# Cross-attention on one core: mixing packed two heads at a time, half of it moved into the next batch, and the softmax division on VectorE

### Which function is being tuned?

```python
qh = (q @ wq + bq).reshape(bs, -1, N_HEAD, D_K).transpose(0, 2, 1, 3)
kh = (k @ wk).reshape(bs, -1, N_HEAD, D_K).transpose(0, 2, 1, 3)
vh = (v @ wv + bv).reshape(bs, -1, N_HEAD, D_K).transpose(0, 2, 1, 3)
attn = jnp.einsum('bhqd,bhkd->bhqk', qh, kh) / temperature
m0 = mask[:, None, :, :] == 0
attn = jax.nn.softmax(jnp.where(m0, -jnp.inf, attn), axis=-1)
attn = jnp.where(m0, 0.0, attn)
out = jnp.einsum('bhqk,bhkd->bhqd', attn, vh)
out = out.transpose(0, 2, 1, 3).reshape(bs, -1, D_MODEL)
return out @ wf + bf
```

### What was edited?

Mixing now takes two heads at a time: the high and the low part of their values stand side by side in one 128-column tile (`v_both`), and the high and the low part of their probabilities in one 256-column tile (`pt_both`), so one matmul makes all the products of the parts, each in its own block of PSUM. ScalarE copies one block out (`mixed_copied`) and VectorE adds three blocks up (`mixed`). Banks 2 and 3 of the mixing (`A2-`, `A3-`, `X2-`, `X3-`) run in the next batch. The multiplication by the reciprocal goes from GpSimd to VectorE, just behind the reciprocal. The context is split in two halves (`C0`, `C1`). The bias of the values is added where the attended rows are split, and one mask buffer is left of two. All three lists have a new order. The diff, cut:

```diff
-ATTENTION = ["K0", "K1", "O", "S0", "K2", "S1", "S2", "K3", "S3", "T0", "S4", "V0", "T1", "S5", "S6", "T2", "V1",
-             "T3", "V2", "S7", "T4", "T5", "V3", "T6", "T7", "A0", "A1", "A2", "A3"]
-ATTENTION_DVE = ["AT", "K0", "O", "M0", "K1", "R0", "M1", "M2", "K2", "R1", "M3", "M4", "R2", "K3", "T0", "R3", "T1",
-                 "M5", "V0", "R4", "M6", "R5", "T2", "T3", "V1", "M7", "R6", "T4", "T5", "R7", "V2", "V3", "T6", "T7",
-                 "C", "Q", "X0", "X1"]
-ATTENTION_ACT = ["AT", "K0", "K1", "E0", "K2", "E1", "E2", "K3", "E3", "T0", "E4", "T1", "V0", "Q", "E5", "T2", "T3",
-                 "V1", "E6", "T4", "T5", "E7", "V2", "V3", "T6", "T7", "C"]
+ATTENTION = ["K0", "A2-", "K1", "S0", "S1", "A3-", "K2", "S2", "K3", "S3", "T0", "V0", "S4", "O", "S5", "V1", "T1",
+             "T2", "S6", "S7", "V2", "T3", "T4", "V3", "T5", "T6", "A0", "A1", "T7"]
+ATTENTION_DVE = ["K0", "X2-", "M0", "K1", "X3-", "R0", "M1", "M2", "K2", "R1", "L", "M3", "R2", "K3", "T0", "R3",
+                 "M4", "O", "M5", "V0", "R4", "T1", "V1", "M6", "T2", "M7", "R5", "R6", "T3", "R7", "V2", "T4", "V3",
+                 "Q", "T5", "C0", "X0", "T6", "C1", "T7", "X1"]
+ATTENTION_ACT = ["K0", "X2-", "K1", "X3-", "E0", "K2", "E1", "H", "E2", "K3", "T0", "E3", "Q", "V0", "E4", "T1",
+                 "V1", "T2", "E5", "E6", "T3", "E7", "V2", "T4", "V3", "T5", "C0", "T6", "X0", "C1", "T7", "X1"]
...
-            v_hi, v_lo = sa("v_hi", [P, C, D], F32R), sa("v_lo", [P, C, D], F32R)
-            pt_hi, pt_lo = sa("pt_hi", [P, PAIRS, C, P], F32R), sa("pt_lo", [P, PAIRS, C, P], F32R)
+            v_both = sa("v_both", [P, C, PAIRS, 2, 64], F32R)
+            pt_both = sa("pt_both", [P, 2, PAIRS, C, P], F32R)
...
-            mask_add = sa("mask_add", [P, 2, KEYS], F32)
+            mask_add = sa("mask_add", [P, KEYS], F32)
             aT = sa("aT", [P, C, P], F32)
+            partly = sa("partly", [64, 2, 256], F32)
...
-                for j in range(PAIRS):
-                    pool.wait_ge(r_done, b * 8 + j + 1)
-                    nc.gpsimd.tensor_tensor(probs[:, j % 4, :], probs[:, j % 4, :], row_inv[:, j:j + 1].to_broadcast([P, KEYS]),
-                                            ALU.mult).then_inc(p_done, 1)
-                pool.wait_ge(p_done, b * 8 + PAIRS)
...
-            def context(b):
+            def context(b, half):
                 act.wait_ge(ctx_in, (b + 1) * 16)
                 if not at_start(b):
                     act.wait_ge(kv_mm, b * 8)
-                nc.scalar.activation(ctx_hi[:, :, :], ctx_raw[:, :, :], ACT.Copy).then_inc(ctx_hi_done, 1)
+                cs = slice(2 * half, 2 * half + 2)
+                nc.scalar.activation(ctx_hi[:, cs, :], ctx_raw[:, cs, :], ACT.Copy).then_inc(ctx_hi_done, 1)
...
+            def mixed_copied(b, bank):
+                act.wait_ge(a_mm, b * 4 + bank + 1)
+                if not (isinstance(b, int) and b == 0 and bank < 2):
+                    act.wait_ge(a_out, b * 8 + bank * 2 - 2)
+                nc.scalar.activation(partly[:, bank % 2, :].rearrange("p (g n) -> p g n", g=2),
+                                     mix[bank % 2][0:64, :].rearrange("p (g l n) -> p g l n", g=2, l=2)[:, :, 1, :],
+                                     ACT.Copy).then_inc(a_copied, 1)
+
+            def attended_high(b):
+                act.wait_ge(a_out, b * 8)
+                for c in range(C):
+                    last = nc.scalar.activation(aT_hi[:, c, :], aT[:, c, :], ACT.Identity, bias=bv_col[:, c:c + 1])
+                last.then_inc(at_hi, 1)
...
                         act.wait_ge(kv_mm, b * 8 + u + 1)
                         if what == "V":
-                            nc.scalar.activation(v_hi[:, j, :], proj[u % 2][:, :], ACT.Copy).then_inc(kv_hi, 2)
+                            nc.scalar.activation(v_both[:, j, :, 0, :], proj[u % 2][:, :].rearrange("p (j n) -> p j n", n=64),
+                                                 ACT.Copy).then_inc(kv_hi, 2)
...
+            mixed_copied(B - 1, 2)
+            mixed_copied(B - 1, 3)
+            attended_high(B)
...
-                dve.wait_ge(ctx_hi_done, b + 1)
-                rest(ctx_lo[:, :, :], ctx_raw[:, :, :], ctx_hi[:, :, :]).then_inc(ctx_lo_done, 1)
+            def context(b, half):
+                cs = slice(2 * half, 2 * half + 2)
+                dve.wait_ge(ctx_hi_done, b * 2 + half + 1)
+                rest(ctx_lo[:, cs, :], ctx_raw[:, cs, :], ctx_hi[:, cs, :]).then_inc(ctx_lo_done, 1)
...
                         nc.vector.reciprocal(row_inv[:, j:j + 1], row_sum[:, j:j + 1]).then_inc(r_done, 1)
+                        dve.wait_ge(r_done, b * 8 + j + 1)
+                        nc.vector.tensor_scalar(probs[:, j % 4, :], probs[:, j % 4, :], row_inv[:, j:j + 1], None,
+                                                ALU.mult).then_inc(p_done, 1)
...
-            def mixed(b, par, pairbank):
-
-                if at_start(b):
+            def mixed(b, par, bank):
+
+                if at_start(b) and bank == 0:
                     dve.wait_ge(bf_added, NT)
-                dve.wait_ge(a_mm, b * 2 + pairbank + 1)
-                groups = slice(2 * pairbank, 2 * pairbank + 2)
-                got = mix[pairbank][:, :].rearrange("p (g n) -> p g n", g=2)
-                for h in range(4):
-                    rows = slice(32 * h, 32 * h + 32)
-                    last = nc.vector.tensor_tensor(
-                        aT[rows, groups, SEQ * par:SEQ * par + SEQ], got[rows, :, SEQ * h:SEQ * h + SEQ],
-                        bv_col[rows, groups].unsqueeze(2).to_broadcast([32, 2, SEQ]), ALU.add)
-                last.then_inc(a_out, 1)
+                groups, rows = slice(bank // 2 * 2, bank // 2 * 2 + 2), [64 * (bank % 2) + DK * h for h in range(2)]
+                got = mix[bank % 2][:, :].rearrange("p (g l h n) -> p g l h n", g=2, l=2, h=2)
+                dve.wait_ge(a_copied, b * 4 + bank + 1)
+                sums = partly[:, bank % 2, :].rearrange("p (g h n) -> p g h n", g=2, h=2)
+                nc.vector.tensor_tensor(sums, got[0:64, :, 0, :, :], sums, ALU.add).then_inc(a_part, 1)
+                dve.wait_ge(a_part, b * 4 + bank + 1)
+                for h in range(2):
+                    low = got[64 + DK * h:64 + DK * h + DK]
+                    nc.vector.tensor_tensor(aT[rows[h]:rows[h] + DK, groups, SEQ * par:SEQ * par + SEQ], low[:, :, 0, h, :],
+                                            sums[DK * h:DK * h + DK, :, h, :], ALU.add).then_inc(a_out, 1)
+
+            def attended_rest(tile):
+                dve.wait_ge(at_hi, tile + 1)
+                for c in range(C):
+                    last = nc.vector.scalar_tensor_tensor(aT_lo[:, c, :], aT[:, c, :], bv_col[:, c:c + 1],
+                                                          aT_hi[:, c, :].bitcast(F32), ALU.add, ALU.subtract)
+                last.then_inc(at_lo, 1)
...
+            mixed(B - 1, 1, 2)
+            mixed(B - 1, 1, 3)
+            attended_rest(NT - 1)
...
+            def mixing(b, first, bank):
+
+                if bank == 0:
+                    pe.wait_ge(kv_lo, b * 8 + 8)
+                if not (first and bank < 2):
+                    pe.wait_ge(a_out, b * 8 + 2 * bank - 2)
+                for n, m in enumerate((4 * (bank // 2) + bank % 2, 4 * (bank // 2) + bank % 2 + 2)):
+                    pe.wait_ge(pt_lo_done, b * 8 + m + 1)
+                    for kt in range(C):
+                        last = pe.matmul(mix[bank % 2][:, 256 * n:256 * n + 256],
+                                         v_both[:, kt, m, :, :].rearrange("p l n -> p (l n)"), pt_both[:, :, m, kt, :],
+                                         start=kt == 0, stop=kt == C - 1)
+                last.then_inc(a_mm, 1)
...
+                            if u == 0 and c % 2 == 0:
+                                pe.wait_ge(ctx_lo_done, b * 2 + 1 + c // 2)
...
-                    elif what == "A":
-                        if j == 0:
-                            pe.wait_ge(kv_lo, b * 8 + 8)
-                        if not first and j % 2 == 0:
-                            pe.wait_ge(a_out, b * 2 - 1 + j // 2)
-                        pe.wait_ge(pt_lo_done, b * 8 + 2 * j + 2)
-                        for kt in range(C):
-                            last = split_matmul(mix[j // 2][:, 256 * (j % 2):256 * (j % 2) + 256],
-                                                v_hi[:, kt, P * j:P * j + P], v_lo[:, kt, P * j:P * j + P],
-                                                pt_hi[:, 2 * j:2 * j + 2, kt, :], pt_lo[:, 2 * j:2 * j + 2, kt, :],
-                                                kt == 0, kt == C - 1)
-                        if j % 2:
-                            last.then_inc(a_mm, 1)
+                    elif what == "A" and not (late and first):
+                        mixing(b - late, first, j)
...
+            mixing(B - 1, False, 2)
+            mixing(B - 1, False, 3)
```

(72 more changed lines are left out.)

### What does the profiler show before the change?

The page is one execution under the profiler, slowest core; times in us unless marked ns, Lnnn a source line. Parts: engine busy times, 40 slices in busy tenths (PEclk is TensorE's granted clock), DMA queues, the critical chain, the costliest instruction groups (busy, mean ns, idle before and its releaser), DMA issues.

```text
span 1225.2 us, 18226 instructions
## 1 busy us (share of the span) xinstructions
PE 1100.6 (90%) x5716; PEld 937.3 (77%) x5717; DVE 810.5 (66%) x1491; ACT 564.2 (46%) x988; POOL 308.9 (25%) x308
## 2 busy tenths in 40 slices
PE   4899999999999999999997789961999999999991
PEld 3688888888888888888876778851788888888881
DVE  5566666676666766666775998957366666466544
ACT  3567555566555665556644232222144444343420
POOL 2533222332223332223322322233011011111100
PEclk9899999999999999999998878865999999999996
DMA  6110111100111101111004100053335565256006
GB/s 258 43 40 6 44 43 43 43 8 35 43 43 43 43 0 43 43 43 43 0 1 146 61 9 0 9 198 107 125 122 214 185 218 214 111 179 232 33 20 223
DMA packets 19443, 101.40 MB, mean 83 GB/s; under 512 B 3344, under 2 KB 3344, under 8 KB 12240
## 3 DMA queue, kind: packets, MB, share of 16 engines
q1 hardware_dynamic: 16288, 90.74, 20.7%
q0 software_dynamic: 3120, 10.23, 2.5%
HBM read 91.78 MB, written 9.18 MB: 82 GB/s over the span
## 4 chain that ended last, share of the span: by engine, by line
PE 78%; DVE 13%; issue 3%; ACT 2%; DMA 2%; POOL 0%; DVEq 0%; SPq 0%; ACTq 0%; POOLq 0%
PE proj L1234 10%; PE proj L1235 10%; PE proj L1236 10%; PE turn L1311 3%; PE gate L1234 3%; PE gate L1235 3%; PE gate L1236 3%; PE up L1236 3%; PE mix L1234 3%; PE up L1235 3%; PE up L1234 3%; PE y_ps L1234 3%; PE y_ps L1236 3%; PE y_ps L1235 3%; PE score L1301 3%
## 5 line engine op out<-in xcount | busy, mean ns | idle before, releaser
L421 POOL TENSOR_TENSOR soft<-soft,row_inv 128x512 f32<-128x512 f32 x128 | 133.2, 1041 | 408.6 <-DVE row_inv L877 408.6
L780 DVE TENSOR_TENSOR w_lo<-w_raw,w_hi 128x2048 fp32r<-128x2048 f32 x46 | 104.0, 2290 | 44.2 <-ACT w_hi L714 38.9
L621 ACT ACTIVATE keys<-proj 64x512 fp32r<-64x512 f32 x128 | 75.8, 592 | 116.3 <-PE proj L1236 114.7
L780 DVE TENSOR_TENSOR keys<-proj,keys 64x512 fp32r<-64x512 f32 x128 | 88.1, 688 | 44.6 <-ACT keys L621 42.2
L714 ACT ACTIVATE w_hi<-w_raw 128x2048 fp32r<-128x2048 f32 x48 | 90.0, 1910 | 51.2 <-PE y_ps L1236 29.3
L626 ACT ACTIVATE soft<-soft,neg_max 128x512 f32<-128x512 f32 x128 | 92.4, 722 | 38.1 <-DVE neg_max L867 35.9
L1234 PE MATMUL proj<-wv_hi,ctx_hi 128*128 128x512 f32 x256 | 104.5, 408 | 0.0
L1234 PE MATMUL proj<-ctx_hi,wk_hi 128*128 128x512 f32 x256 | 100.9, 394 | 0.9 <-ACT qT L598 0.9
L1235 PE MATMUL proj<-ctx_lo,wk_hi 128*128 128x512 f32 x256 | 100.6, 393 | 0.0
L1236 PE MATMUL proj<-wv_hi,ctx_lo 128*128 128x512 f32 x256 | 100.4, 392 | 0.0
L1235 PE MATMUL proj<-wv_lo,ctx_hi 128*128 128x512 f32 x256 | 100.4, 392 | 0.0
(11 more groups left out here) (259 smaller groups left out, 2948.1 us busy)
## 6 DMA issues: line engine op xcount, KB each, us to landing
w_raw<-in_gate_up SPq DMA_DIRECT2D x16, 2048.0 KB, 7.6
ctx_raw<-in_ctxT SPq DMA_DIRECT2D x16, 1024.0 KB, 5.2
w_raw<-in_down SPq DMA_DIRECT2D x16, 1024.0 KB, 4.8
mask_raw<-in_mask SPq DMA_DIRECT2D x32, 128.0 KB, 5.1
w_raw<-results SPq DMA_DIRECT2D x8, 512.0 KB, 7.3
resid<-in_x SPq DMA_DIRECT2D x2, 1024.0 KB, 7.7
l_raw<-in_wk SPq DMA_DIRECT2D x2, 1024.0 KB, 5.9
normed_rows<-xn SPq DMA_DIRECT2D x8, 256.0 KB, 6.6
```

Of the source, the lines that this page charges most:

```text
L421: nc.gpsimd.tensor_tensor(probs[:, j % 4, :], probs[:, j % 4, :], row_inv[:, j:j + 1].to_broadcast([P, KEYS]), ALU.mult).then_inc(p_done, 1)
L621: nc.scalar.activation(keys[own, j, half, :], proj[u % 2][own, :], ACT.Copy).then_inc(kv_hi, 1)
L780: return nc.vector.tensor_tensor(out_lo, whole, hi.bitcast(F32), ALU.subtract)
```

### How long did it take before?

| | before |
|---|---|
| median of 3 runs | 1226.77 us |
| profiled execution, its own time | 1226.94 us |
| its span | 1225.2 us |
| TensorE busy | 1100.6 us (90%) |
| VectorE busy | 810.5 us (66%) |
| ScalarE busy | 564.2 us (46%) |
| GpSimd busy | 308.9 us (25%) |
| mean granted TensorE clock | 0.945 |

### Did it help?

Run time went down by 1.5%.

The changed kernel takes 1208.17 us (median of 4 runs, 1206.57 to 1209.4) beside 1226.5 us for the kernel before: ratio 0.9849, 95% interval 0.9832 to 0.9866. That is 18.3 us less, where 28.8 us had been forecast.

The account below looks back on a forecast made before the run. TensorE was taken to bound the attention (78.2 of 80 us busy). At most 2.7 us a batch gained, less 0.9 us lost at the context, gave 1.8 us x 16 = 29 us: 1198 us, range 1178 to 1222.

Parts of the forecast that it names:

- The mixing's saving: TensorE's mixing: 32 packed matmuls in place of 48, at 0.121 us each, 1.9 us less a batch.
- The wait for the last values: TensorE ahead of the mixing: the 0.79 us wait should mostly go, as transposes now stand in between.
- The context's split giving back 0.9 us a batch: Next keys waiting for the split context, with less mixing to hide behind: an estimated 0.9 us a batch lost.
- VectorE's work of about 31 us a batch: VectorE in the attention: from 25.5 to about 31 us, in a batch of about 35 us, leaving little slack.
- eight multiplications: Added on VectorE per batch: eight at the mask step's 0.42 us, 3.4 us.
- The attended rows: Added on VectorE per batch: about 0.5 us for the attended rows in four pieces.
- The slower outcome that the forecast named: VectorE, waiting in order for ScalarE, stretches the batch to about 38.5 us, ending at 1243 us; slower: 0.13.
- GpSimd's release giving nothing by itself: GpSimd, freed of the multiplication by the reciprocal: claimed to gain nothing by itself.
- At most 43 us of gain: TensorE's path: upper limit from fewer mixing matmuls and the lost wait, 2.7 us a batch, 43 us in all.

### Why the forecast had the direction and the mechanism, and a gain that was too large

The kernel was forecast to fall from 1226.8 to 1198 us and fell to 1208.17 us (ratio 0.9849, 0.9832 to 0.9866). The main cause of the gain: packed mixing puts 32 matmuls a batch on TensorE's path where there were 48, and TensorE is what bounds the attention. With 16 such matmuls a batch put back into the changed kernel it took 1238.67 us, 30.5 us more, 1.91 us for each of 16 batches. Of that saving, a new stall of 1.0 us at each batch boundary, where the next keys wait for the second half of the context, takes half back: with that stall alone removed, by the order of two lists, the kernel took 1192.81 us, 15.4 us less. (Such differences are good to about 1 us.)

- **The mixing's saving, 1.9 us a batch: right.** It was read as 48 matmuls in 5.82 us, 0.121 us each, so 1.9 us for 16, and putting 16 back cost 1.91 us a batch.
- **The wait for the last values, 0.79 us a batch, "should mostly go": wrong, and this step made the gain too large.** The reason given was that transposes now stand between the last values and the mixing. They had stood there before: eight transposes, then 1.82 us from their start to the first mixing matmul, in both kernels. The stall of 1.0 us stayed. The 0.79 us x 16 = 12.6 us of this step are more than the 10.5 us by which the forecast gain of 28.8 us exceeds the measured 18.3 us.
- **The same step had a second fault: it treated two waits of one chain as two terms.** Behind the last value product comes VectorE's low part of it, then, without a gap, the next steps in its list down to the second half of the context. When three mixing matmuls were let past the wait for the last values, the stall there shrank by about 0.4 us, but the kernel took 1208.09 us, no less: the wait inside the next keys grew by as much. With the context's two halves put together first, the same edit brought 6.6 us (1192.81 to 1186.25 us). So starting the mixing earlier brings nothing in the changed kernel while the context comes no earlier. What filling the stall with transposes that weren't there before would have brought, no run shows: making the last values one set of transposes earlier added a new wait of 1.5 us, and the kernel took 1215.74 us.
- **The context's split giving back 0.9 us a batch: right in place, and in size too.** TensorE stalls 0.89 us at the second half of the context, behind the takeout of the mixture and a transposed part on VectorE, and loses 0.11 us more at the next matmul; removing the stall brought 1.03 us for each of 15 boundaries. The forecast had argued the place, but had set the size without adding it up, so that the size fits is partly luck.
- **VectorE's work of about 31 us a batch: right (31.0 us), and not the limit.** The total hides an error: eight multiplications took 4.3 us, not 3.4 us. The attended rows added about 0.2 us where 0.5 us was set; what made up for the rest is not shown, so the total came out partly by luck. With the multiplication given back to GpSimd, VectorE's busy time fell from 68.3 to 59.5 of 80 us and the kernel took 1206.66 us, within the range of the changed kernel's runs. The slower outcome that the forecast named, a VectorE that stretches the batch, didn't come, and with both waits shortened TensorE was listed as busy for 239.66 of 240 us with VectorE at 89%.
- **GpSimd's release giving nothing by itself: right as far as the same run shows**, in which the multiplication moved as a whole, off GpSimd and onto VectorE, is worth nothing.
- **The range, 1178 to 1222 us, was wider than its own terms.** At most 43 us of gain would have given 1184 us, so nothing in the sum leads to the lower end.

The sum with the measured terms is 1.91 us for the mixing less 1.0 us for the context, and 0.2 us for a wait of the scores for the keys, 0.38 us in every second batch before, which no longer shows in the waits: 1.1 us a batch, 18 us in all. The measured gain is 18.3 us, but that fit is partly luck: a batch got shorter by 1.22 us, so 0.1 us a batch is not accounted for, and about 1.2 us is lost again at the attention's end.

The Trainium skill's page "Perfetto Trace Analysis" (Optimization Strategy) advises to look for gaps on the engine being optimised and to find what blocks it; it adds that the same gap repeated "can mean there isn't enough SBUF/PSUM for the next tile". The two gaps of about 1.0 us here repeat in every batch, and each was followed back to the step of VectorE that ends it; no buffer had to be added, as a new order of VectorE's and ScalarE's lists removed one of them (1192.81 us).

### What carries over to other kernels?

When an engine's in-order list feeds several waits of the critical engine, follow the chain from the last product they share: waits behind one another on it don't add up, and letting the engine past the first only lengthens the second. Before counting a wait as gone, check what stood in front of it in the old trace, not only what stands there in the new order. A high busy share of the feeding engine didn't tell here what held the kernel: at 85% the place of one 1.2 us step was worth 15 us, and taking an eighth of that engine's work away was worth nothing.

### What did the runs show of the hardware that was not expected?

The multiplication on VectorE takes 0.487 us as a rule, but 15 of the 128 took 0.81 to 0.95 us. They are those that start while GpSimd is splitting the next batch's queries (3.14 us a batch). VectorE's and GpSimd's timelines at one of them, kernel after:

```profile
294.58 0.95 DVE L897 TENSOR_SCALAR soft<-soft,row_inv 128x512 f32<-128x512 f32 x1
295.46 0.15 DVE L895 RECIPROCAL row_inv<-row_sum 128x1 f32<-128x1 f32 x1
295.64 0.49 DVE L897 TENSOR_SCALAR soft<-soft,row_inv 128x512 f32<-128x512 f32 x1
```

```profile
292.10 3.15 POOL L417 TENSOR_TENSOR qbd_lo<-qT,qbd_hi 32x256 fp32r<-32x256 f32 x4 [34.51 <-PE score L1347]
```

The first ends at 295.53 us, 0.28 us after GpSimd's last piece (295.25 us), and so do the other fourteen, each 0.28 or 0.29 us after it; the next, with GpSimd idle, takes 0.49 us. The Trainium skill's page "SBUF — State Buffer" (Who interferes with whom) says that a VectorE operation such as `tensor_scalar` in a mode that uses both ports contends with GpSimd for a shared pair of ports, and that the later one blocks until the earlier is done; the trace agrees that VectorE waits for the end of GpSimd's work, with up to 0.47 us lost once a batch; in which mode the multiplication ran is not shown. The loss is off the critical path here: VectorE still sits idle for 0.41 us, waiting for ScalarE, ahead of the low part of the last values.
